# Token mixing and expert routing of a fused vision and text model: two loops joined into one pipeline

## The diff under test

Mixing and routing become one loop over the 16 groups. In a step, a new group (lag 0) is normalised and projected; the group before it (lag 1) runs its recurrence, output projection and residual; the one before (lag 2) its whole feed-forward, from the second normalisation to `c_h`; routing follows at lags 3 (up to the best two) and 4 (ranks, slots, scatter). Before, mixing alone took lags 0 to 4. The waits for `c_h` to reach 16 ahead of routing go away; routing waits for its own group's `c_h`. The logits, ranks and turned rows share PSUM banks with mixing's projections, with new waits between them, and ranks and their counts now have one bank instead of two each. `d_places` is split in two, the residual's centring takes two instructions instead of three, and the buffers that routing uses are moved (mostly out of the space that mixing uses). Some semaphores are merged; the image and expert loads keep their order.

```diff
             def c_transpose(g, u):
...
-                wait(pe, c_h2F, g - 2)
+                wait(pe, c_h2F, g - 1)
+                wait(pe, d_xF, g - 2)
                 c_features_of(xn8[:, u % 2, :]).then_inc(ln_xT, 1)
...
             def c_kvr(g, u):
                 pe.wait_ge(ln_xF, LC + g + 1)
                 wait(pe, c_kvS, g)
+                wait(pe, d_slots, g - 3)
+                pe.sem_inc(go, 1)
+                wait(pe, d_lgS, g - 2)
                 pe.matmul(bank(K_, P, FD), flat(c_wk), xF8[:, u % 2, :], start=True, stop=True)
                 pe.matmul(bank(V_, P, FD), flat(c_wv), xF8[:, u % 2, :], start=True, stop=True)
-                wait(pe, c_r2S, g - 2)
+                wait(pe, c_r2S, g - 1)
+                wait(pe, d_rows, g - 2)
                 pe.matmul(bank(R_, P, FD), flat(c_wr), xF8[:, u % 2, :], start=True, stop=True).then_inc(c_kv, 1)

             def c_out(g, u):
...
             def c_transpose2(g, u):
                 pe.wait_ge(c_xn2, g + 1)
-                pe.wait_ge(ln_xF, LC + ahead(g, 3))
+                pe.wait_ge(ln_xF, LC + ahead(g, 2))
                 wait(pe, c_h2F, g)
+                wait(pe, d_xF, g - 1)
...
                     if half == 0:
-                        pe.wait_ge(c_kvS, ahead(g, 3))
+                        pe.wait_ge(c_kvS, ahead(g, 2))
                         wait(pe, c_r2S, g)
+                        wait(pe, d_rows, g - 1)
...
-            c_order = ((4, c_values(0)), (4, c_values(1)), (3, c_transpose2), (3, c_mix(0)), (0, c_transpose), (0, c_kvr),
-                    (3, c_mix(1)), (1, c_out))
+            def d_transpose(g, u):
+                pe.wait_ge(d_xn, g + 1)
+                wait(pe, d_xF, g)
+                pe.sem_inc(go, 1)
+                pe.wait_ge(ln_xF, LC + ahead(g, 3))
+                pe.wait_ge(c_h2F, ahead(g, 2))
+                for q in range(4):
+                    mm = pe.transpose(PS[:, T_, q * NTOK:(q + 1) * NTOK], dxn[:, u % 2, q * P:(q + 1) * P], ident[0:NTOK, 0:NTOK])
+                mm.then_inc(d_xT, 1)
+
+            def d_logits(g, u):
+                pe.wait_ge(d_xF, g + 1)
+                wait(pe, d_lgS, g)
+                pe.sem_inc(go, 1)
+                pe.wait_ge(c_kvS, ahead(g, 3))
+                pe.matmul(bank(V_, P, NVX), ones[:, :],
+                          d_br[:, 0:2, :].rearrange("p b e -> p (b e)").unsqueeze(1).broadcast_to([1, NV // 2, 2 * NX]),
+                          start=True, stop=True)
+                for q in range(NV // 2):
+                    mm = pe.matmul(PS[:, V_, q * 2 * NX:(q + 1) * 2 * NX], dxF[:, u % 2, q * P:(q + 1) * P],
+                                   flat(d_wr), start=False, stop=True, skip_group_check=True)
+                mm.then_inc(d_lg, 1)
+
+            def d_turn_back(g, u):
+                pe.wait_ge(c_kvS, ahead(g, 3))
+                pe.wait_ge(c_r2S, ahead(g, 2))
+                wait(pe, d_rows, g)
+                for q in range(NV // 2):
+                    mm = pe.transpose(PS[:, R_, q * P:(q + 1) * P], dxF[:, u % 2, q * P:(q + 1) * P], ident[:, :])
+                mm.then_inc(d_rowT, 1)
+
+            def d_ranks(g, u):
+
+                pe.wait_ge(d_ohs, g + 1)
+                wait(pe, d_slots, g)
+                pe.sem_inc(go, 1)
+                pe.wait_ge(c_kvS, ahead(g, 4))
+                oh = OHs[u % 2]
+                pe.matmul(bank(K_, P, NVX), d_trib[:, :], oh[:, :], start=True, stop=True)
+                for b in range(1, NV):
+                    pe.matmul(PS[:, K_, b * NX:NVX], d_oneb[:, :], oh[:, 0:(NV - b) * NX],
+                              start=False, stop=True, skip_group_check=True)
+                for b in range(NV):
+                    mm = pe.matmul(PS[:, K_, NVX:NVX + NX], d_oneb[:, :], oh[:, b * NX:(b + 1) * NX],
+                                   start=(b == 0), stop=(b == NV - 1))
+                mm.then_inc(d_rank, 1)
+
+            c_order = ((4, d_ranks), (2, c_transpose2), (2, c_mix(0)), (2, c_mix(1)), (3, d_transpose), (0, c_transpose),
+                    (3, d_logits), (3, d_turn_back), (2, c_values(0)), (2, c_values(1)), (1, c_out), (0, c_kvr))
...
-            pe.wait_ge(c_h, NR)
...
-            grouped(pe, NR, (1, d_transpose), (1, d_logits), (1, d_turn_back), (1, d_ranks))
...
-            c_order = ((0, c_squares), (1, c_exps), (3, c_features2), (0, c_scale1), (2, c_squares2), (0, c_features), (2, c_sums),
-                    (3, c_relu2(0)), (0, c_kvs), (3, c_relu2(1)))
+            c_order = ((2, c_squares2), (2, c_sums), (4, d_gate_exp), (3, d_squares), (0, c_squares), (1, c_exps), (2, c_features2),
+                    (2, c_relu2(0)), (2, c_relu2(1)), (3, d_features), (0, c_features), (3, d_logitsS), (3, d_keep),
+                    (0, c_scale1), (0, c_kvs))
...
-            act.wait_ge(c_h, NR)
...
-            grouped(act, NR, (0, d_squares), (1, d_features), (1, d_logitsS), (2, d_gate_exp), (2, d_keep))
...
-            c_order = ((3, c_power2), (0, c_power))
+            def d_scatter(g, u):
+                pool.wait_ge(d_slots, g + 1)
+                pool.wait_ge(d_rows, g + 1)
+                pool.wait_ge(d_tokc, g + 1)
+                pool.sem_inc(go, 1)
+                for b in range(NV):
+                    for k in range(2):
+                        pool.indirect_dma_start(XD, bass.IndirectOffsetOnAxis(SLu[:, u % 2, k, b:b + 1], 0),
+                                                XG[:, u % 2, b, k, :], None).then_inc(scat[u % 2], 16)
+
+            pool.wait_ge(zeros_out, 16 * (NBLK // 16))
+            c_order = ((2, c_power2), (3, d_power), (0, c_power), (4, d_label), (4, d_scatter))
...
-            pool.wait_ge(c_h, NR)
...
-            grouped(pool, NR, (2, d_scatter(0, 2)), (0, d_power), (1, d_label), (2, d_scatter(2, NV)))
...
             def c_resid(g, u):
                 dve.wait_ge(c_wod, g + 1)
                 wait(dve, c_xn2, g - 1)
-                s_, m_ = cst2[:, u % 2, 0, :], cst2[:, u % 2, 1, :]
+                s_ = cst2[:, u % 2, 0, :]
                 v = rows_of(bank(OO, NTOK, GDC))
-                link = Link(dve, chain5, g, 2)
-                link.base += 12 * NG
-                link(dve.tensor_reduce(s_, v, AX_X, ALU.add))
-                link(dve.tensor_scalar(m_, s_, -1.0 / D, None, ALU.mult))
-                dve.tensor_tensor(rows_of(hc2[:, u % 2, :]), v, each_row(m_), ALU.add).then_inc(n2_xc, 1)
+                Link(dve, c_res, g, 1)(dve.tensor_reduce(s_, v, AX_X, ALU.add))
+                dve.scalar_tensor_tensor(rows_of(hc2[:, u % 2, :]), each_row(s_), -1.0 / D, v, ALU.mult, ALU.add).then_inc(n2_xc, 1)
...
-            c_order = ((0, c_ln), (1, c_wkv1), (3, c_norm2), (0, c_var), (2, c_resid), (4, c_end), (0, c_norm), (1, c_wkv2),
-                    (2, c_var2s))
...
-            dve.wait_ge(c_h, NR)
...
-                link.base += 2 * NG + NG * 5 + 2 * NR
+                u = u % 2
+                dve.wait_ge(c_h, g + 1)
+                dve.sem_inc(go, 1)
+                link = Link(dve, d_cen, g, 2)
...
-            def d_places(g, u):
-
+            def d_pages(g, u):
+
+                u = u % 2
...
+            def d_places(g, u):
+                u = u % 2
+                n = 1 - u
+                link = Link(dve, d_chain, g, 14, 8)
...
-            grouped(dve, NR, (0, d_center), (1, d_norm), (2, d_places), (0, d_var), (1, d_best))
+            c_order = ((3, d_center), (0, c_ln), (2, c_var2s), (1, c_wkv1), (2, c_norm2), (4, d_pages), (3, d_var), (0, c_var),
+                    (4, d_places), (3, d_norm), (0, c_norm), (1, c_wkv2), (3, d_best), (2, c_end), (1, c_resid))
...
+            grouped(dve, NR, *c_order, unroll=4, start=3)
```

More of the change, by code:

```diff
@@ L42 @@
 WLOADS = 8
+WALL_END = 16464
 GD = 8
@@ L54 @@
 C_LINKS = 7
+E_IN = 16 * (NG // 4)
 FD = (GD // 2) * NTOK
@@ L202, in build @@
         rstd = sb("rstd", [P, 2, 8])
[L203 to L206, removed]
+        lnb = sb("lnb", [P, 2 * (3 * GC + FC)])
+        tn, tdn = Arena(lnb), Arena(lnb)
+        xc = tn("xc", [P, 2, GC])
+        sq = tn("sq", [P, 2, GC])
+        xn = tn("xn", [P, 2, GC])
+        xF = tn("xF", [P, 2, FC])
         rq = [tabs(f"rq{i}", [P, NTOK]) for i in range(3)]
@@ L284, in build @@
         r2S = tc("r2S", [NTOK, GDC])
-        assert tc.at <= 16560
+        assert tc.at <= WALL_END
         EX = tcx("EX", [P, 6, GD // 2, WD])
@@ L292, in build @@
         kk2 = tcx("kk2", [P, 2, 4 * FH])
+        td.at = WALL_END
         def bf(name, n):
@@ L298, in build @@
         OHs = [bf(f"OHs{u}", NVX) for u in range(2)]
[L299 to L304, removed]
+        XG = sb("XG", [P, 2, NV, 2, ROW])
+        dxc = tdn("dxc", [NTOK, 2, GDC])
+        dsq = sb("dsq", [NTOK, GDC])
+        dxn = sb("dxn", [NTOK, 2, GDC])
         dxF = td("dxF", [P, 2, 2 * FC])
         dst = td("dst", [NTOK, 2, 4, GD])
-        Lg = tdx("Lg", [P, 2, NV, NX])
+        Lg = tdn("Lg", [P, 2, NV, NX])
         m8 = td("m8", [P, 2, NV, 8])
@@ L318, in build @@
```

(161 more changed lines are left out.)

75 lines of the change are left out of this document (20 added, 55 removed).

## The computation

```python
# _L1_attn_ref (mixing), on the normalised tokens
h = _ln(x, g1, b1)
k, v, sr = h @ Wk, h @ Wv, sigmoid(h @ Wr)
y = _wkv(spatial_decay / Tlen, spatial_first / Tlen, k, v)
x = x + sr * y @ Wo
h2 = _ln(x, g2, b2)
kk = jnp.square(jax.nn.relu(h2 @ Wk_ffn))
x = x + sigmoid(h2 @ Wr_ffn) * (kk @ Wv_ffn)
...
# _L1_ffn_ref (routing and experts), on the normalised result
logits = xf @ Wr + br
topk_logits, topk_idx = jax.lax.top_k(logits, TOP_K)
gates = jax.nn.softmax(topk_logits, axis=1)
...
for e in range(E):
    h = jax.nn.relu(xf @ W1[e] + b1[e])
    y = h @ W2[e] + b2[e]
    out = out + combine[:, e:e + 1] * y
```

## Baseline

| | us |
|---|---|
| median of 3 runs | 2397.83 (2394.84 to 2399.24) |
| profiled execution, its time | 2407.94 |
| profiled execution, its span | 2406.1 |
| PE busy | 1868.7 (78%) |
| DVE busy | 1619.9 (67%) |
| ACT busy | 1083.0 (45%) |
| POOL busy | 1086.6 (45%) |

### One profiled run, no edit

One profiled execution on the slowest core, in us unless ns is written; L12 is line 12 of the kernel. 1 busy time (PEld: TensorE's weight loads), 2 busy tenths in 40 slices (PEclk: granted clock), 3 DMA queues, 4 the chain that ended last, 5 costly groups with the idle time before them and its releaser, 6 DMA issues. The chain is left out here.

```text
span 2406.1 us, 52037 instructions
## 1 busy us (share of the span) xinstructions
PE 1868.7 (78%) x16279; PEld 1451.4 (60%) x16279; DVE 1619.9 (67%) x5056; ACT 1083.0 (45%) x3422; POOL 1086.6 (45%) x878
## 2 busy tenths in 40 slices
PE   5779887999999999999999647766533333999970
PEld 2247776777777777777777425555322223888860
DVE  0037774378888888888888679999588874332323
ACT  2277773244444444444444339888322212444430
POOL 0026662033443344444343422222188885777772
PEclk9989997699999999999999658798655555555555
DMA  9920000000000000000000000000300001222216
GB/s 294 255 100 0 0 0 1 1 2 2 2 1 0 0 0 0 0 0 0 0 0 1 1 0 1 1 0 1 142 22 23 23 22 42 56 55 52 53 35 165
DMA packets 84167, 81.47 MB, mean 34 GB/s; under 512 B 58481, under 2 KB 72945, under 8 KB 82161
## 3 DMA queue, kind: packets, MB, share of 16 engines
q1 hardware_dynamic: 69744, 65.48, 10.2%
q0 software_dynamic: 14336, 14.91, 1.9%
HBM read 53.68 MB, written 26.67 MB: 33 GB/s over the span
## 5 line engine op out<-in xcount | busy, mean ns | idle before, releaser
L1436 POOL DMA_INDIRECT expert_rows<-arena x256 | 245.9, 960 | 95.1 <-issue 78.7
L1054 ACT ACTIVATE arena<-PS 128x384 f32<-128x384 f32 (+4 forms) x384 | 179.2, 485 | 215.6 <-PE PS L635 67.9
L1573 DVE TENSOR_REDUCE XR<-PS 128x2 f32<-128x192 f32 (+2 forms) x768 | 173.7, 280 | 104.9 <-PE PS L668 104.9
L1423 POOL DMA_INDIRECT routed_rows<-XR,SLu x192 | 201.2, 1048 | 74.9 <-issue 68.6
L668 PE MATMUL PS<-arena 32*128 32x96 f32 (+2 forms) x3072 | 234.1, 285 | 0.0
L668 PEld LDWEIGHTS PS<-arena 32*128 32x128 f32 x3072 | 198.4, 192 | 20.7
L1369 POOL TENSOR_TENSOR arena<-arena,mhalf 96x16 f32<-96x16 f32 x32 | 93.3, 2916 | 241.5 <-DVE arena L1619 241.5
L1090 ACT ACTIVATE XR<-PS 128x256 f32<-128x256 f32 x512 | 167.3, 380 | 67.1 <-PE PS L683 66.9
L1054 ACT ACTIVATE XR<-PS 128x384 f32<-128x384 f32 (+1 forms) x160 | 83.5, 522 | 222.1 <-PE PS L702 167.7
L1296 ACT ACTIVATE XR<-arena 128x256 f32 x256 | 106.6, 416 | 164.2 <-DVE arena L1967 89.1
L1577 DVE TENSOR_TENSOR XR<-PS,XR 128x192 f32<-128x192 f32 (+2 forms) x768 | 172.3, 278 | 0.0
(11 more groups left out here) (307 smaller groups left out, 4743.9 us busy)
## 6 DMA issues: line engine op xcount, KB each, us to landing
arena<-in_x_dram SPq DMA_DIRECT2D x32, 784.0 KB, 10.7
routed_rows<-zt SPq DMA_DIRECT2D x16, 528.0 KB, 6.0
arena<-routed_rows SPq DMA_DIRECT2D x64, 132.0 KB, 2.4
arena<-in_t_experts_dram SPq DMA_DIRECT2D x8, 1024.0 KB, 12.4
expert_rows<-arena POOLq DMA_INDIRECT x256, 2.1
WP<-in_t_pack_dram SPq DMA_DIRECT2D x1, 3425.0 KB, 19.2
routed_rows<-XR,SLu POOLq DMA_INDIRECT x192, 2.2
XR<-expert_rows SPq DMA_DIRECT2D x4, 768.0 KB, 13.9
```

The costliest lines, as they stand in the source:

```text
L1054: return act.activation(dst, src, ACT.Identity, **kw)
L1423: pool.indirect_dma_start(XD, bass.IndirectOffsetOnAxis(SLu[:, u, k, b:b + 1], 0), XG[:, u, b, k, :], None).then_inc(scat[u], 16)
L1436: pool.indirect_dma_start(YD, bass.IndirectOffsetOnAxis(yi[:, u % 4, k:k + 1], 0), yb[:, u % 4, k, :], None).then_inc(e_st[u % 2], 16)
L1573: dve.tensor_reduce(negmax[:, p, j, :], PS[:, S_:S_ + 2, S_AT[j]:S_AT[j] + QB * (j + 1)], AX_X, ALU.max, negate=True).then_inc(b_max, 1)
```

## Measured

The kernel now needs 0.86% less time.

The changed kernel took 2375.95 us (median of 10 runs, 2374.54 to 2387.3), the kernel before 2396.92 us (10 runs, 2393.09 to 2410.26). The ratio is 0.9914, with a 95% interval of 0.9894 to 0.9934: 21 us less, where 45 were forecast. The time lies inside the forecast range (2328 to 2390); the direction was right, the gain less than half of what was forecast.

The account below looks back on a forecast made before the run. The prediction took VectorE to bound both loops. Of 78 us idle time it took off 22 us for the drain and 11 us for step waits, leaving 45 us saved: 2353 us, between 2328 and 2390.

Parts of the forecast that it names:

- VectorE bounds both loops: Steady mixing and routing before the change: VectorE sets the pace, busy 192.3 and 165.7 of 200 us.
- the 1.9 us wait for GpSimd's power: Routing before the change: of 3.1 us VectorE idles per group, 1.9 us is this wait, ahead of the normalisation.
- 16.7 with 16.0: Steady mixing before the change: a step of 16.7 us per group, with 16.0 us of VectorE work.
- the joining would win back idle time of VectorE: Joined loop: VectorE's work stays nearly the same and fills its former waits; 78 us of idle time could be won.
- The sum, 78 - 22 - 11 = 45 us: Whole kernel: winnable VectorE idle time, less the joined loop's drain and its steps' waits, gives 45 us saved.
- the waits of the steady part: Joined steps: the long chain leaves VectorE waiting 0.8 us per step, 11 us over 14 steps.
- the fill: Start of the joined loop: the sum takes off nothing for VectorE idling there.
- 78 us: VectorE's idle time from 1650 to 2010 us: mixing's drain, routing's fill and routing's own waits, all winnable.
- 22 us for the joined loop's drain: Last two joined steps: only routing's lags 3 and 4 run, with unfilled TensorE and ScalarE chains, costing 22 us.
- The fear that the chain through TensorE would outlast VectorE by 5 us per step: Joined steps at a lower clock: 70 us lost against 56 won over 14 steps, 2412 us; chance of slower 0.09.

## Review

### Why the prediction had the direction right and the size wrong

The main cause of the measured outcome, 21 us less (2396.92 to 2375.95): before, routing's step of 18.1 us was set by GpSimd, which issued 12 indirect transfers per group at 1.06 us each with 0.3 us between them, plus 1.9 us for a power and the labels. Its busy time of 162.5 us and 39.6 us of gaps filled all of a 200 us stretch. VectorE needed only 14.9 of the 18.1 us. In the joined loop these transfers run during mixing's VectorE work: a group takes 33.7 us instead of 17.2 + 18.1 = 35.3. Nearly all that was won lies in these steps: fills and drains idle VectorE for 42.0 us in the joined loop, against 40.5 us in the two loops. The cause was tested from both sides. With half the transfers left out, the kernel before was 38 us faster (some 30 of it in routing's steps of 15.8 us, the rest mostly behind the last group), while the changed kernel's steady step stayed at 33.69 us. With the power moved ahead of the transfers and nothing left out, routing's late steps stayed at 17.8 to 18.3 us and the kernel was not faster (ratio 1.0020).

Point by point:

- **The reading that VectorE bounds both loops was wrong for routing.** VectorE was busy 83% of that stretch and GpSimd 80%; the higher number was taken for the bound and the 1.9 us wait for GpSimd's power for a latency. The Trainium skill, "Perfetto Trace Analysis", section "Identifying the Most-Contended Engine", also says to take the engine with the highest occupancy. Here it points to VectorE, and the measurement decides against it: the 0.3 us between two transfers does not count as busy, but GpSimd starts nothing in it either. GpSimd's rows with their "issue" idle time, in the trace of before, would have told it. (For mixing VectorE is the bound, but its step is 17.2 us with 16.6 of work, not 16.7 with 16.0: twelve groups were counted in 200 us where 11.6 fit. The sum doesn't use it.)
- **That the joining would win back idle time of VectorE was right**, though for another reason than the prediction's: VectorE's mixing work now stands beside GpSimd's transfers. The wait for routing's power, 25.3 us over 13 steps before, is gone from the steady steps.
- **The sum, 78 - 22 - 11 = 45 us, failed in two terms: the waits of the steady part and the fill.** The sum took the idle time from mixing's end to routing's end, 78 us, as what can be won, and took off 22 us for the joined loop's drain and 11 us for waits in its steps. The steady waits were mis-sized: 0.8 us per step was an estimate with nothing measured behind it, and 30.2 us were measured over 371 us. Of these 12.0 us are gaps under 0.12 us between dependent instructions, about 1.1 us per group, which the two loops had before as well (0.4 + 0.7) and which the joining did not remove: they were counted as winnable. The other 18 us are waits and longer gaps. The fill was put at nothing: the joined pipeline is five groups deep, and VectorE idles 23.2 us in its first 116 us. The drain was sized well: 22 us forecast, 18.8 measured, 11.4 of it two waits of 5.7 us for routing's logits. The idle time to start from was 88.1 us: 78 leaves out 13 us ahead of its start and has 3 us behind VectorE's last slot. So 88.1 - 23.2 - 30.2 - 18.8 leaves 15.9 us, and with 6.5 us less work 22.4 us, against 22.5 measured in the region.
- **The fear that the chain through TensorE would outlast VectorE by 5 us per step was not borne out, but the chain is near.** In four steps the clock averaged only 0.55 to 0.77 over 6 us at the output and the projections, against 1.00 in seven others, and in these four VectorE waited 1.2 to 1.7 us for ScalarE's squares, 5.6 us in all. With the recurrence's reciprocal left out, 2.2 us of VectorE's work per step, the mean step fell by only 1.1 us: the steps with the high clock in that place fell from 32.6 to 33.3 us to 30.8 to 32.2, those with the low one stayed (33.0 to 35.7, then 33.0 to 36.1). Eight added matmuls per step elsewhere raised the mean clock by 0.05 and changed no step. That the low clock causes these waits is not shown.
- **The shorter lags were not judged in the prediction.** With the short lags kept and the loops cut apart, the kernel took 2608.08 us, 8.2% more than before (1.0767 to 1.0878): 27.2 us for mixing and 21.7 us for routing. In the joined step the stages of the other part stand between a result and its use, which would make the short lags affordable; the joined loop with longer lags, which would show what they are worth there, was not run.

What stays open: the clock at the output and the projections was not changed by itself, and a joined loop with the old long lags was not tried.

### What to carry to other kernels

Test an engine for being full by its busy time plus the gaps in which it waited for nothing, and do it for the engine that issues small transfers first: here 80% busy was full and 83% busy was not. When two pipelines are joined, the gain per step is at most the sum of the two steps less the largest of the engines' summed needs, gaps between dependent instructions included: here at most 35.3 - (31.0 + 1.1) = 3.2 us, of which waits in the joined step left 1.6. Do not count on fill and drain: the one fill and drain of the deeper pipeline idled VectorE for 42 us, as much as those of the two loops before. Lags as short as these cost 8.2% without the other part's work in the step, so check what stands between a result and its use.

### What the runs showed of the hardware

- An indirect transfer of 128 rows of 264 bytes held GpSimd for 1.06 us on average, with mostly 0.3 us ahead of the next in which it started nothing; twelve of them cost about 16 us. In the joined loop the mean was 1.19 us, beside more VectorE work (why is not shown); the steps there are as long with half the transfers.
- Adding 1.7 us of TensorE work per step (201.2 instead of 186.2 us busy over nine steps) raised the mean granted clock of the steps by 0.05 and left it at 0.54 and 0.55 in two windows of 6 us at the output and the projections, where it had been 0.55. The mean clock of a stretch does not tell the clock at the place that matters. The Trainium skill, "TensorE: Matmul & The Clock Gate", section "What's actually happening", describes a gate with two levels that follows TensorE's recent activity. The rows agree with the two levels: the same pairs of matmuls of 128 columns in the output took 0.63 us in a step where the window's clock was 0.55 and 0.38 us in the next, where it was 1.00.
